# A transformer block with mixture of experts on 8 cores: PSUM of scores and relative keys as one ring of two 1024-column pairs

**Profile.** The page is one execution under the profiler, slowest core; times in us unless marked ns, Lnnn a source line. Parts: engine busy times, 40 slices in busy tenths (PEclk is TensorE's granted clock), DMA queues, the critical chain, the costliest instruction groups (busy, mean ns, idle before and its releaser), DMA issues.

```text
span 1889.2 us, 41297 instructions; the slowest of 8 cores (1840.5 to 1889.2 us)
## 1 busy us (share of the span) xinstructions
PE 1371.6 (73%) x13133; PEld 881.0 (47%) x13133; DVE 829.5 (44%) x2139; ACT 837.8 (44%) x1538; POOL 278.8 (15%) x330
## 2 busy tenths in 40 slices
PE   0899867777778777877777775304996595598987
PEld 0444334455555555655555554203654353355553
DVE  3332136667776878977878786300010000000101
ACT  1333256777776777876767674001211111112120
POOL 5000100000000000000000000050334133143330
PEclk9999959889998999999999999656998798799998
DMA  9414376889999899987777666888699799916764
GB/s 184 95 46 129 106 153 198 241 264 299 312 313 322 268 291 293 297 260 228 254 226 256 210 223 147 170 187 143 116 155 187 146 172 190 210 48 120 143 105 120
DMA packets 226672, 369.66 MB, mean 196 GB/s; under 512 B 74671, under 2 KB 123983, under 8 KB 217250
## 3 DMA queue, kind: packets, MB, share of 16 engines
q1 hardware_dynamic: 193458, 260.85, 46.1%
q0 software_dynamic: 33008, 106.17, 29.7%
HBM read 411.27 MB, written 147.07 MB: 296 GB/s over the span
## 4 chain that ended last, share of the span: by engine, by line
PE 51%; DMA 14%; issue 12%; ACT 7%; another core or an unknown queue 6%; DVE 6%; POOL 1%; SPq 1%; DVEq 0%; ACTq 0%; POOLq 0%
PE ps_s L1044 11%; PE ps_t L894 9%; PE ps_s L918 6%; PE ps_y L1022 5%; PE ps_t L1022 5%; PE ps_s L980 3%; PE ps_s L940 3%; PE ps_s L913 3%; DMA rs<-prv_sb 3%; PE ps_y L966 3%; ACT p_sb L637 3%; DMA bm<-p_sb 2%; DMA xb_sb<-xs 2%; PE ps_s L933 2%
## 5 line engine op out<-in xcount | busy, mean ns | idle before, releaser
L1044 PE MATMUL ps_s<-xb_sb,w_sb 128*128 128x256 bf16 x1920 | 244.8, 290 | 181.4 <-DMA xb_sb<-xs 153.3
L626 ACT CAST prv_sb<-ps_s 128x512 bf16<-128x512 f32 (+3 forms) x448 | 240.8, 541 | 220.2 <-PE ps_s L933 175.0
L665 ACT ACTIVATE hT_sb<-ps_s,b_sb 128x256 bf16<-128x256 f32 x240 | 99.3, 471 | 529.5 <-PE ps_s L1044 453.3
L637 ACT ACTIVATE p_sb<-s_sb,mx_sb 128x128 bf16<-128x128 f32 (+15 forms) x256 | 309.6, 1209 | 31.6 <-DVE mx_sb L760 24.6
L1044 PEld LDWEIGHTS ps_s<-xb_sb,w_sb 128*128 128x128 bf16 x1920 | 196.4, 104 | 229.1 <-issue 196.1
L675 DVE COPY pt_sb<-ps_t 128x1024 bf16<-128x1024 bf16 (+7 forms) x480 | 262.9, 549 | 77.3 <-PE ps_t L894 62.5
L940 PE MATMUL ps_s<-k_sb,qz_sb 128*128 128x512 bf16 (+3 forms) x640 | 226.8, 357 | 78.9 <-DVE mx_sb L760 70.3
L760 DVE CUSTOM_DVE_ANT_0 s_sb<-ps_s,rel_sb,mx_sb 128x512 f32<-128x512 f32 (+3 forms) x384 | 247.5, 645 | 19.4 <-DVE mx_sb L760 16.3
L874 DVE SCALAR_TENSOR_TENSOR xg_sb<-ps_t,meta_sb,xg_sb 128x512 f32<-128x512 f32 x30 | 22.5, 751 | 510.8 <-PE ps_t L1024 501.4
L894 PE MATMUL ps_t<-eye_sb,p_sb 128*128 128x128 bf16 x2176 | 190.7, 223 | 51.1 <-ACT p_sb L637 35.7
L894 PEld LDWEIGHTS ps_t<-eye_sb,p_sb 128*128 128x128 bf16 x2176 | 144.6, 99 | 150.4 <-issue 117.3
(11 more groups left out here) (127 smaller groups left out, 1378.3 us busy)
## 6 DMA issues: line engine op xcount, KB each, us to landing
rs<-prv_sb SPq DMA_DIRECT2D x72, 512.0 KB, 4.5
pd_sb<-bm SPq DMA_DIRECT2D x72, 512.0 KB, 6.1
rel_sb<-rs SPq DMA_DIRECT2D x64, 576.0 KB, 5.9
bm<-p_sb SPq DMA_DIRECT2D x64, 576.0 KB, 4.7
xt_sb<-x SPq DMA_DIRECT2D x32, 512.0 KB, 6.4
x_spill<-xt_sb SPq DMA_DIRECT2D x16, 512.0 KB, 4.7
w_sb<-w POOLq DMA_DIRECT2D x8, 1024.0 KB, 16.9
xs<-fill_sb SPq DMA_DIRECT2D x30, 260.0 KB, 4.3
```

What stands on the lines that cost most here:

```text
L626: act.copy(prv(u, a, e), ps_s[k][:, 0:e - a]).then_inc(s_free[k], 1)
L637: act.activation(pw(u, 0, n), s_sb[:, u % 2 * T:u % 2 * T + n], AF.Exp, bias=neg_max(u, last), scale=-1.0, accum_out=sums(u)).then_inc(s_e ...
L665: act.activation(hT(n, m), ps_s[m // 2 % 4][:, m % 2 * 256:m % 2 * 256 + 256], AF.Relu, bias=b1_sb[:, q * 16 + m:q * 16 + m + 1]).then_inc ...
L1044: ins = pe.matmul(ps_s[m // 2 % 4][:, m % 2 * 256:m % 2 * 256 + 256], w1(q, kk, kk + 1)[:, m * 128:(m + 1) * 128], xb(n)[:, kk * 256:(kk + ...
```

**Old kernel.**

- time, median of 3 runs: 1901.05 us (1894.65 to 1926.31)
- time of the profiled execution: 1890.8 us
- span of its slowest core (core 3): 1889.2 us
- spans of all cores: 1840.5 to 1889.2 us
- busy over the span: PE, DVE, ACT, POOL: 1371.6, 829.5, 837.8, 278.8 us
- DVE passes over scores (L760): 640, 410.8 us busy
- ACT casts of relative products (L626): 448, 240.8 us busy
- PE at the score matmul (L940), waiting for DVE's passes, 900 to 1200 us: 36.0 us in 47 waits, the longest 1.8 us

**Computes.**

```python
def attn(x, w_attn, w_proj, embk, embv):              # x is layernormed
    q, k, v = split_heads(x @ w_attn)
    idx = arange(T); rel = tril(idx[:, None] - idx[None, :])
    rk, rv = embk[rel], embv[rel]
    att = einsum('bhtd,bhsd->bhts', q, k) * scale + einsum('bhtd,tsd->bhts', q, rk)
    att = softmax(where(idx[None, :] <= idx[:, None], att, -inf))
    y = einsum('bhts,bhsd->bhtd', att, v) + einsum('bhts,tsd->bhtd', att, rv)
    return y.transpose(0, 2, 1, 3).reshape(B, T, C) @ w_proj

x = x + attn(layernorm(x), ...)
probs = softmax(layernorm(x) @ Wr + br); expert = argmax(probs); p = max(probs)
x = x + p * (relu(xn @ W1[expert] + b1[expert]) @ W2[expert] + b2[expert])
```

**Patch.** Four PSUM tensors of one bank become two pairs of 1024 columns. In the attention stage score chunks (now up to 1024 columns), the relative products of a head (now all in one piece), the projection and the logits take the two pairs in turn. One pass of DVE, one cast of ACT and one residual addition then cover up to 1024 columns; a matmul still writes 512. `PAD` zeros ahead of each head's relative scores served keys farther than 1023; where more than 384 columns are needed a block of 512 zeros (`ZW + PAD`) at the start of the tensor is read as the first half of a two-part access. `XW`, the width of a row of `q_sb` and of the sorted tokens in DRAM, goes from 1040 to 1032. The first stage keeps its two rings of single banks, which are halves of the pairs.

```diff
+ZW = 128
+RELW = ZW + 6 * (PAD + NK)
...
-XW = 1040
+XW = 1032
...
-def chunks(n):
-    return [(c, min(c + 512, n)) for c in range(0, n, 512)]
+def chunks(n, width=512):
+    return [(c, min(c + width, n)) for c in range(0, n, width)]
+
+
+def key_chunks(v):
+    return chunks((v // 16 + 1) * 128, 1024)
...
-    order = [("r", v, c) for v in range(R_AHEAD) for c in range(len(chunks(distances(v // 16))))]
+    order = [("r", v, 0) for v in range(R_AHEAD)]
...
-        keys = range(len(chunks((n // 16 + 1) * 128)) if n < NV else 0)
-        ahead = range(len(chunks(distances((n + R_AHEAD) // 16))) if n + R_AHEAD < NV else 0)
+        keys = range(len(key_chunks(n)) if n < NV else 0)
...
-        for c in range(4):
+        for c in range(3):
             if c in keys:
                 order.append(("qk", n, c))
-            if c in ahead:
-                order.append(("r", n + R_AHEAD, c))
+            if c == 0 and n + R_AHEAD < NV:
+                order.append(("r", n + R_AHEAD, 0))
             if c == 0 and 0 <= n - 1 < NV:
                 order.append(("exp", n - 1, 0))
...
-    rbanks = Ring(2)
+    vbanks = Ring(2)
+    pairs = Ring(2)
...
+    for kind, a, b in stage2:
+        if kind in ("qk", "r"):
+            pairs.take((kind, a, b))
...
-        elif kind == "proj":
-            for dc in range(2):
-                banks.take((kind, a, dc))
-        elif kind == "lg":
-            banks.take((kind, a))
+        elif kind in ("proj", "lg", "rk"):
+            pairs.take((kind, a))
...
-            rel_sb = A(nc.sbuf_tensor("rel_sb", [128, 6 * (PAD + NK)], BF16))
+            rel_sb = A(nc.sbuf_tensor("rel_sb", [128, RELW], BF16))
...
-            ps_s = [A(nc.psum_tensor(f"ps_s{k}", [128, 512], F32)) for k in range(4)]
+            ps_w = [A(nc.psum_tensor(f"ps_w{k}", [128, 1024], F32)) for k in range(2)]
...
+        ps_s = [ps_w[k // 2][:, k % 2 * 512:(k % 2 + 1) * 512] for k in range(4)] + [ps_w[k][:] for k in range(2)]
...
-                    a, e = chunks(distances(u // 16))[b]
-                    k = bank_ready(act, ("r", u, b))
-                    act.copy(prv(u, a, e), ps_s[k][:, 0:e - a]).then_inc(s_free[k], 1)
+                    nd = distances(u // 16)
+                    k = bank_ready(act, ("r", u, 0))
+                    act.copy(prv(u, 0, nd), ps_s[k][:, 0:nd]).then_inc(s_free[k], 1)
...
-                    if e <= lo:
-                        zero = rel(u, -1, 0)
-                        bias = AP(zero.tensor, zero.offset, [zero.ap[0], [0, e - a]])
+                    out, scores = s_sb[:, u % 2 * T + a:u % 2 * T + e], ps_s[k][:, 0:e - a]
+                    if lo - a > PAD:
+                        near = rel(u, a + 512 - lo, a + 512 - lo + 1)
+                        bias = AP(near.tensor, 0, [near.ap[0], [near.offset, 2], [1, 512]])
+                        out, scores = [t.rearrange("p (n c) -> p n c", n=2) for t in (out, scores)]
                     else:
                         bias = rel(u, a - lo, e - lo)
-                    dve.tensor_tensor_reduce(s_sb[:, u % 2 * T + a:u % 2 * T + e], ps_s[k][:, 0:e - a], bias, -1.0,
-                                             3.0e38 if b == 0 else neg_max(u, b - 1), ALU.add, ALU.min,
+                    dve.tensor_tensor_reduce(out, scores, bias, -1.0, 3.0e38 if b == 0 else neg_max(u, b - 1), ALU.add, ALU.min,
                                              neg_max(u, b)).then_inc(s_free[k], 1)
...
-                    for dc in range(2):
-                        k = bank_ready(dve, ("proj", u, dc))
-                        dve.tensor_tensor(x[:, dc * 512:(dc + 1) * 512], ps_s[k][:], x[:, dc * 512:(dc + 1) * 512],
-                                          ALU.add).then_inc(s_free[k], 1)
-                    bank_done(dve, ("proj", u, 0))
-                    bank_done(dve, ("proj", u, 1))
+                    k = bank_ready(dve, ("proj", u))
+                    dve.tensor_tensor(x, ps_s[k], x, ALU.add).then_inc(s_free[k], 1)
+                    bank_done(dve, ("proj", u))
...
-                    a, e = chunks(nd)[b]
                     o = (u % 2) * ND + ND - nd
-                    k = bank_free(("r", u, b))
-                    pe.matmul(ps_s[k][:, 0:e - a], q_pair(u), ekr_sb[:, o + a:o + e],
-                              start=True, stop=True).then_inc(s_full[k], 1)
+                    k = bank_free(("r", u, 0))
+                    for a, e in chunks(nd):
+                        ins = pe.matmul(ps_s[k][:, a:e], q_pair(u), ekr_sb[:, o + a:o + e], start=True, stop=True)
+                    ins.then_inc(s_full[k], 1)
...
-                    pe.matmul(ps_s[k][:, 0:e - a], q_alone(u), k_pair(u, a, e), start=True, stop=True).then_inc(s_full[k], 1)
+                    for c, d in chunks(e - a):
+                        ins = pe.matmul(ps_s[k][:, c:d], q_alone(u), k_pair(u, a + c, a + d), start=True, stop=True)
+                    ins.then_inc(s_full[k], 1)
```

More of the change, by code:

```diff
@@ L179, in build @@
     banks = Ring(2)
-    rbanks = Ring(2)
+    vbanks = Ring(2)
+    pairs = Ring(2)
     tbanks = Ring(2)
     grp_no = {}
-    for kind, a, b in stage1 + stage2:
-        if kind in ("k", "qk"):
+    for kind, a, b in stage1:
+        if kind == "k":
             banks.take((kind, a, b))
-        elif kind in ("q", "v", "r"):
-            rbanks.take((kind, a, b))
+        elif kind in ("q", "v"):
+            vbanks.take((kind, a, b))
         elif kind == "xtr":
             tbanks.take((kind, a))
+    for kind, a, b in stage2:
+        if kind in ("qk", "r"):
+            pairs.take((kind, a, b))
         elif kind == "t":
@@ L194, in build @@
             tbanks.take((kind, a))
-        elif kind == "proj":
-            for dc in range(2):
-                banks.take((kind, a, dc))
-        elif kind == "lg":
-            banks.take((kind, a))
+        elif kind in ("proj", "lg", "rk"):
+            pairs.take((kind, a))
     bank_of = {key: (k, use) for key, (k, use) in banks.at.items()}
-    bank_of.update({key: (2 + k, use) for key, (k, use) in rbanks.at.items()})
+    bank_of.update({key: (2 + k, use) for key, (k, use) in vbanks.at.items()})
+    bank_of.update({key: (4 + k, use) for key, (k, use) in pairs.at.items()})
     with ExitStack() as gctx:
@@ L238, in build @@
         s_wq = [sem(f"s_wq{k}") for k in range(3)]
-        s_full = [sem(f"s_full{k}") for k in range(4)]
-        s_free = [sem(f"s_free{k}") for k in range(4)]
+        s_full = [sem(f"s_full{k}") for k in range(6)]
+        s_free = [sem(f"s_free{k}") for k in range(6)]
         s_tfull = [sem(f"s_tfull{k}") for k in range(2)]
@@ L371, in rel @@
         def rel(v, a, b):
-            o = v % 6 * (PAD + NK) + PAD
+            o = ZW + v % 6 * (PAD + NK) + PAD
             return rel_sb[:, o + a:o + b]
@@ L408, in neg_max @@
             return mx_sb[:, o:o + 1]
-        def key_chunks(v):
-            return chunks((v // 16 + 1) * 128)
         def count(u, ring, by=16):
@@ L516, in sync_prog @@
                     for v in (2 * u, 2 * u + 1):
-                        for c in range(len(chunks(nd))):
-                            bank_done(sp, ("r", v, c))
+                        bank_done(sp, ("r", v, 0))
                     if u >= NSLOT:
@@ L530, in sync_prog @@
                             bank_done(sp, ("qk", v, len(key_chunks(v)) - 1))
-                    sp.dma_start(out=AP(rel_sb[:].tensor, (u % 3) * 2 * (PAD + NK) + PAD,
-                                        [[6 * (PAD + NK), 128], [PAD + NK, 2], [1, nn]]),
+                    sp.dma_start(out=AP(rel_sb[:].tensor, ZW + (u % 3) * 2 * (PAD + NK) + PAD,
+                                        [[RELW, 128], [PAD + NK, 2], [1, nn]]),
                                  in_=AP(rs.tensor, slot + WR - 1 - nn, dram_skew)).then_inc(s_rd[u % 3], 16)
@@ L555, in sync_prog @@
                 elif kind == "xst":
-                    bank_done(sp, ("proj", i, 0))
-                    bank_done(sp, ("proj", i, 1))
+                    bank_done(sp, ("proj", i))
                     sp.dma_start(out=x_spill[i * 128:(i + 1) * 128, :], in_=xt_sb[:]).then_inc(s_spill[i % 2], 16)
@@ L611, in scalar_prog @@
                     act.copy(AP(q_sb[:].tensor, 4 * g * XW + p * 128, [[NT * XW, 128], [XW, 4], [1, 128]]),
-                             ps_s[k][:].rearrange("p (s t) -> p s t", s=4)).then_inc(s_free[k], 1)
+                             ps_s[k].rearrange("p (s t) -> p s t", s=4)).then_inc(s_free[k], 1)
                 elif kind == "k":
                     k = bank_ready(act, (kind, g, p))
-                    act.activation(k_sb[:, p * T + g * 512:p * T + (g + 1) * 512], ps_s[k][:], AF.Copy,
+                    act.activation(k_sb[:, p * T + g * 512:p * T + (g + 1) * 512], ps_s[k], AF.Copy,
                                    scale=cst_sb[:, 3:4]).then_inc(s_free[k], 1)
@@ L649, in scalar_prog @@
                     k = tbank_ready(act, ("xt", u))
-                    bank_ready(act, ("proj", u, 1))
```

(21 more changed lines are left out.)

**Estimate beforehand.** It took the attention stage as paced by work handed from PE to DVE and ACT and back, no engine full. 30 us saved less 10 lost took 1901 to 1881 us, 8 times in 10 between 1848 and 1918.

**Outcome.** Slower: a run takes 2.6% more time than it did.

The changed kernel takes 1959.16 us (median of 10 runs, 1942.72 to 2020.49) against 1917.38 us for the kernel before (10 runs): a ratio of 1.026, 95% interval 1.0195 to 1.0325. It is slower, by about 2.6%; whether by more than 2% the interval leaves just open. (Medians here are over all runs, ratios over those without the slower state that a chip has in some executions.) The profiled execution took 1952.56 us, its slowest core (core 3) spans 1951.0 us.

The account below looks back on a forecast made before the run.

Parts of the forecast that it names:

- the later exponential: Attention, tiles 12 to 15: the exponential follows the full cast, about 0.65 us later in one head in four; 10 us lost.
- the second score chunk's wait for the whole first pass: Attention scores: a head's second chunk must wait for DVE's whole first pass, a DVE copy lying between; no us given.
- the saved work: Attention stage: half of DVE's 40 us and 10 us of ACT's saving become time, 30 us less.
- A pass costs 0.21 us beside its columns, a cast 0.15: Fixed costs in attention: fewer passes save DVE about 40 us in tiles 8 to 15, fewer casts save ACT 29.
- The strongest way to the other side: 128 later attention heads: half wait 0.65 us for ACT's cast as well as DVE's pass, gain eaten; about 1935 us.
- The stretch with full DMA: Tiles 4 to 7, 420 to 600 us, DMA engines 98% busy: almost nothing expected from the 64 passes saved there.

**Why the prediction was wrong.**

The prediction was 1881 us, 20 us less than before: 30 us of shorter work of DVE and ACT that would become time, less 10 us for an exponential that comes later. The kernel became 2.6% slower. Three steps of that sum failed: the later exponential was mis-sized and put in the wrong tiles, the second score chunk's wait for the whole first pass was priced at nothing, and the saved work was counted as time.

**The main cause.** In the changed kernel ACT's list has one cast of 1.01 us over all relative products of a head ahead of the exponential. ACT sits idle until PE has made these products (96.1 us of such waits in tiles 8 to 11 on core 3, 49.0 before), though the scores of the exponential have long been complete: it started 3.65 us after its last pass there, 1.59 before (means over the heads, median over the cores). ACT's copy of transposed probabilities, which PE needs to go on, comes behind both. PE's waits for it don't add up to more than before (20.9 us, 24.5 before), but the long ones became more: stops of over 1.5 us ahead of the far transposes (those of `pd_sb`, the probabilities sorted by distance) went from 2.8 to 7.6 a core. They come on top of new waits for the first pass over the scores, and PE's granted clock fell. In tiles 8 to 11 the low clock (the time at the lower of the two levels of the granted clock) went from 18.8 to 70.0 us, and PE's time for the same matmuls from 210.8 to 235.1 us. With the exponential put ahead of the cast, and nothing else changed, the attention stage went from 972.8 us back to 925.0, where the kernel before had 916.3: 47.8 of the 56.5 us. The low clock went back to 18.8 us, ACT's waits for relative products to 26.1, the exponential's delay to 0.85 us, and the long stops ahead of the far transposes to 0.3 a core. The same move in the kernel before made it 22.9 us longer, so those 48 us undo a loss that comes with the change. The runs show what the order costs; that it does so through the clock is read from these profiles. Moving the casts ahead of the exponential in the kernel before, at the old widths and on the old banks, lost 30.0 us by itself.

The time of the slowest core shows less of it: 1.8% slower than before with the exponential ahead, against 2.6% without, with intervals that overlap. The median core of a run, averaged over the runs behind these ratios, spans 1867 us in the kernel before, 1922 in the changed one and 1885 with the exponential ahead: 37 of 55 us come back. (The single runs lie up to 16 us from their kernel's mean.)

Point by point:

- *A pass costs 0.21 us beside its columns, a cast 0.15; 40 us come off DVE in tiles 8 to 15 and 29 off ACT.* The rows came out so: 1221 ns for 1024 columns against 1.28 us by that sum, 53.1 us less of passes over all tiles (54 by the sum), and 29.7 us less of casts. But the time in which the engines were busy fell by only 37 and 8.4 us, because an instruction of these rows overlaps the one behind it; a cast saves ACT far less than its row says.
- *Half of DVE's and some of ACT's saving becomes time, 30 us.* This step failed. Neither engine was what the attention stage waited for in the sense of being full; the path went through PE, and PE waited for single instructions. Two narrow ones that let PE go on after the first were worth more than one wide one that is 0.27 us cheaper. In tiles 12 to 15, which lose two passes a head, the saving shows in two runs: 307.2 us with the exponential ahead and 309.1 with the residual added in two halves, against 321.6 before. In the changed kernel they took 319.2, with 37.5 us of low clock against 17.1 before; in those two runs the low clock was 15.4 and 17.1 us. So a saving of 12 to 14 us can be had, and by these numbers the clock took most of it in the changed kernel. It isn't there in every order: with wide passes on one pair and narrow casts on the other the low clock was 13.7 us, and these tiles took 320.4.
- *The second score chunk waits for the whole first pass, though a copy of DVE lies between.* It was named and priced at nothing. The copy occupies DVE; it doesn't occupy PE. In tiles 8 to 11 PE's wait for passes went from 16.4 to 48.4 us. With wide scores alone, and casts of 512 columns as before, it was 64.7 us, with the clock at 0.97 as before, and these tiles took 28.9 us more. With the short chunk of each head's scores multiplied first they took 21.9 us less than in the changed kernel, and the low clock fell from 70.0 to 39.3 us, so this wait is the second part of the loss, mostly by what the clock does behind it: on core 3 15.9 us of the gain are busy time of PE.
- *The exponential comes 0.65 us later, in one head of four of tiles 12 to 15: 10 us.* The mechanism was right, the place and size were not, and this is the step with the most behind it. The prediction took it from a timeline of tile 15, the longest rows of scores. The exponential came 2.1 us later in tiles 8 to 11 and 1.75 us later in tiles 12 to 15, since ACT also waited for PE's relative products. It costs most in tiles 8 to 11 (39.9 of the 47.8 us that its new place gave back), and it was priced as the delay alone, without what a stop of PE does to the clock.
- *The strongest way to the other side: scores and relative keys take turns on two pairs, so that heads wait for ACT's cast, 1935 us.* (Its own figures, 0.65 us in 64 heads and no gain, make 1943.) The sign was there, but not the mechanism: in tiles 8 to 15 of the profiled core no wait of PE ended with a cast, and with scores and relative products on banks of their own, and casts of 512 columns, the kernel was as slow (1.0329).
- *The stretch with full DMA changes little.* Right: tiles 4 to 7 took 202.5 us against 199.7.
- *The projection* was left out of the sum. It now takes a whole pair, and the residual's one wide addition holds that pair up; the step with the projection grew by 1.2 to 4.4 us in each of tiles 1 to 11. The additions as two halves gave 11 us of the attention stage back, some 8 of them in these steps; most of the growth is not explained by it.

The two halves of the change don't add. The attention stage took 45.7 us more than before with the wide casts alone (scores still in chunks of 512), 42.8 more with the wide scores alone, and 56.5 with both. They seem to share what they take: while PE stops for a pass, ACT can catch up (waits for ACT's copies of 8.7 us with wide scores alone, 24.5 before). No run tried this reading.

For the loss by the clock, the page "TensorE: Matmul & The Clock Gate" of the Trainium skill (section Terms) puts the penalty of throttled time at that time multiplied by one minus the clock's ratio. By that, the 51.2 us more of low clock, at 1.2 instead of 2.4 GHz, are worth an estimated 26 us; the trace agrees, with 24.3 us more of PE busy time on core 3.

What stays open: with the exponential ahead the attention stage of the profiled execution is 8.7 us longer than before, but the whole kernel is 1.8% (0.6 to 2.9%) slower, more than that. The same profile is 11.2 us longer behind the last exponential (709.4 us against 698.2), where these profiles scatter by 16 us. The width of the token rows, alone 1.0037 (0.9985 to 1.0088), may be a part of it. Also open is why the exponential ahead costs 22.9 us in the kernel before; that more of the low clock (35.8 us) and more long stops ahead of the far transposes (9.5 a core) come with it was measured, not what brings them. And of the wide casts' 45.7 us, 30.0 are what their place costs with narrow casts; whether the rest is the width or the single pair wasn't tried, but PE waited for a cast for only about 1 us in all in tiles 8 to 15 of core 3, which speaks against the pair.

**What to carry to other kernels.**

A wider instruction saves its fixed cost once and gives its result later; where an in-order engine waits for the result, count the wait (here the 1.22 us of a pass instead of the first half of it), and give the saving only to the stretch in which the wide engine itself is what ends last. Where one engine serves two others from one in-order list, look at what stands ahead of the instruction that somebody waits for: swapping two lines of the list was worth 48 us here, and minus 23 us in the kernel with other widths, so the order has to be measured again whenever a width is changed. Price a stop of PE not by its length alone: read the granted clock behind such stops first.

**What the runs showed of the hardware.**

The clock's reaction to stops was larger than the stops. With the wide casts alone PE's idle time in tiles 8 to 11 grew by about 9 us on core 3 (the 292 us less 226.8 busy, against 267 less 210.8), and its busy time by 16.0 us for the same matmuls. The stops that stood ahead of the falls of the clock in that run were mostly those in front of the far transposes (the last stop of over 1 us ahead of 73 of the 114 falls in these tiles, all cores), as this one of 2.14 us:

```profile
694.94 1.00 ACT L679 COPY pt_sb<-ps_t 128x1024 bf16<-128x1024 bf16 x1
...
696.09 0.61 PE L898 MATMUL ps_t<-eye_sb,pd_sb 128*128 128x128 bf16 x8 [2.14 <-ACT pt_sb L679]
```

In the changed kernel they were more often those in front of a score matmul (101 of 142 falls).

With wide scores alone idle time was larger still (87.5 us, by the same difference), and the granted clock stayed at 0.97. So the clock didn't go by the sum of idle time. The table has, for tiles 8 to 11, the stops of PE of over 1.5 us (mean a core) by what stands behind them, and the low clock (median over the cores).

| kernel | ahead of far transposes | ahead of score matmuls | low clock, us |
|---|---|---|---|
| before | 2.8 | 5.0 | 18.8 |
| changed, exponential ahead | 0.3 | 7.8 | 18.8 |
| wide scores alone | 0 | 9.5 | 20.5 |
| before, exponential ahead | 9.5 | 5.8 | 35.8 |
| changed, short chunk first | 8.0 | 3.5 | 39.3 |
| before, both casts first | 7.5 | 6.3 | 41.2 |
| wide casts alone | 7.8 | 8.0 | 56.3 |
| changed | 7.6 | 7.8 | 70.0 |
| changed, residual in halves | 6.5 | 7.8 | 71.7 |

The low clock is long where both kinds of long stops are frequent, and where one kind is nearly gone it is as short as before. No single stop of PE in the changed kernel's tiles 8 to 11 was longer than 3.2 us on any core. This is an observation over nine kernels: each run changed more than the stops, and none changed their number by itself.
